# Finishing, normalising and projecting blocks inside the third propagation

### Which function is being tuned?

```python
edge_index = jnp.stack([src, dst])
h = jnp.maximum(_layernorm(x, axis=-1), 0.0)
x = x + _L0_gnn_ref(h, edge_index, L0_gnn_w_i, L0_gnn_w_j)      # attention over edges
h = jnp.maximum(_layernorm(x, axis=-1), 0.0)
x = x + _L1_gnn_ref(h, edge_index)                              # normalised neighbour sum
h = jnp.maximum(_layernorm(x, axis=-1), 0.0)
x = x + _L2_gnn_ref(edge_index, h)       # three propagations; (h0 + h1 + h2 + h3) / 4
h = jnp.maximum(_layernorm(x, axis=-1), 0.0)
x = x + _L3_gnn_ref(h, edge_attr_64, edge_weight, edge_weight_n2, Wq, Wk, Wv, src, dst)

# _L3_gnn_ref, H = 4 heads of D = 16
q_i = jnp.einsum('nhd,hde->nhe', xh, Wq)[idx_i]
k_j = jnp.einsum('nhd,hde->nhe', xh, Wk)[idx_j]
alpha = (q_i * wh * k_j).sum(axis=-1) / jnp.sqrt(d)
alpha = alpha * (pair_mask * phi_r_cut)[:, None]
v_j = jnp.einsum('nhd,hde->nhe', xh, Wv)[idx_j]
out = jax.ops.segment_sum(alpha[..., None] * v_j, idx_i, num_segments=n)
```

### What was edited?

It has two parts. In the third propagation, DVE now finishes each pair of blocks after its window (sum, mean, variance, normalised and rectified), ACT takes the root and copies, and PE transposes and projects the pair to query, key and value in one matmul of 384 columns, one and two windows later. The counts of this propagation are issued by SP, behind its last loads for the scatter, and no longer by ACT; the load of `x` (`tmp`) moves there too. The table now holds keys and values, so the projection with `Wv` at the end goes; instead two whole-array additions of 49 blocks each end the kernel, and the output leaves in two halves. In the ranking stage the 16 matmuls that place a part's slots run in two halves, behind the third and the fourth group of ranks, where they ran together behind the fourth.

```diff
+        def load_counts(eng, p, w, first, last):
+
+            for k in range(first, last):
+                if not (p == 0 and isfirst(w) and k < RINGC):
+                    eng.wait_ge(s_cuse, w * ACH + (p * NW * ACH + k + 1 - RINGC))
+                part = k * CA // HALFB
+                a0 = k * CA - part * HALFB
+                eng.dma_start(cring[:, k % RINGC, :, :],
+                              countfile[part][bass.ds(w, 1), :, a0:a0 + CA, :].rearrange("o s a d -> (o s) a d")
+                              ).then_inc(s_c[k % RINGC], 16)
...
-            sp.wait_ge(s_y, LAST + 1)
+            load_counts(sp, 2, 0, 0, ACH)
+            sp.wait_ge(s_tab, 5 * 32)
+            sp.wait_ge(s_x1, 16)
+            sp.dma_start(tmp, node_rows(xfile)).then_inc(s_xr, 16)
+            with sp.Fori(1, NW) as w:
+                load_counts(sp, 2, w, 0, ACH)
+
+            sp.wait_ge(s_prc, NW)
             tv = node_rows(table[LAST])
             sp.dma_start(tv[:, :, 0:F], tmp).then_inc(s_tab, 16)
             sp.dma_start(tv[:, :, F:2 * F], h_sb).then_inc(s_tab, 16)
+            sp.wait_ge(s_y, LAST + 1)
             sp.wait_ge(s_tab, 32 * (LAST + 1))
...
             sp.wait_ge(s_y, LAST + 2)
-            sp.dma_start(node_rows(out[0:(NBLK - 1) * P, :]), x_sb[:, 0:NBLK - 1, :]).then_inc(s_out, 16)
+            sp.dma_start(node_rows(out[0:half * P, :]), x_sb[:, 0:half, :]).then_inc(s_out, 16)
+            sp.wait_ge(s_y, LAST + 3)
+            sp.dma_start(node_rows(out[half * P:(NBLK - 1) * P, :]), x_sb[:, half:NBLK - 1, :]).then_inc(s_out, 16)
             sp.dma_start(out[(NBLK - 1) * P:N, :], x_sb[0:REST, NBLK - 1, :]).then_inc(s_out, 16)
-            sp.wait_ge(s_out, 32)
+            sp.wait_ge(s_out, 48)
...
-            def into_slots(i, q):
+            def into_slots(i, q, groups):
 
                 n = i * NPART + q
-                pe.wait_ge(s_slot, n + 1)
-                if not (isfirst(i) and q < 2):
-                    pe.wait_ge(s_kept, n * PG - PG)
-                for t in range(PT):
+                if groups[0] == 0:
+                    pe.wait_ge(s_slot, n + 1)
+                    if not (isfirst(i) and q < 2):
+                        pe.wait_ge(s_kept, n * PG - PG)
+                for t in range(groups[0] * JT, groups[-1] * JT + JT):
                     k = t // JT
                     for r in range(2):
                         mm = nc.tensor.matmul(bank[6 + q % 2][:, k * NBLK:k * NBLK + NBLK], hot_slot[:, q % 2, k, :, t % JT],
                                               marked[:, q % 2, r, k, 0:NBLK, t % JT],
                                               start=(t % JT == 0 and r == 0), stop=(t % JT == JT - 1 and r == 1))
-                mm.then_inc(s_placed, 1)
+                if groups[-1] == PG - 1:
+                    mm.then_inc(s_placed, 1)
...
-                    if part_before(i, q, 1):
-                        into_slots(*part_before(i, q, 1))
+                        if k >= PG // 2 and part_before(i, q, 1):
+                            into_slots(*part_before(i, q, 1), range(2 * k - PG, 2 * k - PG + 2))
 
             turns(pe, ITERS, rank_tiles)
-            into_slots(ITERS - 1, NPART - 1)
+            into_slots(ITERS - 1, NPART - 1, range(PG))
...
+            def turn(w, par):
+                pe.wait_ge(s_hn, w + 1)
+                if not isfirst(w):
+                    pe.wait_ge(s_trc, w)
+                nc.tensor.transpose(bank[4][:, 0:P], turned_in[:, par, :], ident[:, :]).then_inc(s_tr, 1)
+
+            def project(w):
+                pe.wait_ge(s_trc, w + 1)
+                if not isfirst(w):
+                    pe.wait_ge(s_prc, w)
+                nc.tensor.matmul(bank[5][:, 0:6 * F], hT[:, :], Wqkv[:, :, :, :].rearrange("p b k f -> p (b k f)"),
+                                 start=True, stop=True).then_inc(s_pr, 1)
+
+            def finish_window(w, par):
+                if not (isinstance(w, int) and w < 2):
+                    project(w - 2)
+                if not isfirst(w):
+                    turn(w - 1, 1 - par)
+
+            pe.wait_ge(s_win, 24 * 16)
...
                 def two_windows(i):
                     for par in range(2):
                         window(p, i * 2 + par, par)
+                        if p == 2:
+                            finish_window(i * 2 + par, par)
 
                 turns(pe, NW // 2, two_windows)
                 if NW % 2:
                     window(p, NW - 1, 0)
-
-            def project(weights, width, n0):
-                def pair(i):
-                    pe.wait_ge(s_two, i + (n0 + 1))
-                    nc.tensor.transpose(bank[0][:, 0:P], two[:, :], ident[:, :]).then_inc(s_tr, 1)
-                    pe.wait_ge(s_trc, i + (n0 + 1))
-                    if n0 > 0 or not isfirst(i):
-                        pe.wait_ge(s_prc, i + n0)
-                    nc.tensor.matmul(bank[1][:, 0:width], hT[:, :], weights, start=True, stop=True).then_inc(s_pr, 1)
-
-                turns(pe, NBLK // 2, pair)
-
-
-            pe.wait_ge(s_win, 24 * 16)
-            project(Wqk[:, :, :, :].rearrange("p b k f -> p (b k f)"), 4 * F, 0)
-
-            pe.wait_ge(s_prc, NBLK // 2)
+                    if p == 2:
+                        finish_window(NW - 1, 0)
+            finish_window(NW, NW % 2)
+            project(NW - 1)
+
+            pe.wait_ge(s_y, LAST + 1)
...
-            project(Wvb[:, :, :].rearrange("p b f -> p (b f)"), 2 * F, NBLK // 2)
...
-                load_counts(p, 0, RINGC, ACH)
-                with act.Fori(1, NW) as w:
-                    load_counts(p, w, 0, ACH)
                 if p < 2:
-                    load_counts(p + 1, 0, 0, RINGC)
-            act.wait_ge(s_tab, 5 * 32)
-            act.dma_start(tmp, node_rows(xfile)).then_inc(s_xr, 16)
-            root(5, slice(1, 2))
-            act.wait_ge(s_m, 1)
-            project(h_sb, 0)
+                    load_counts(act, p, 0, RINGC, ACH)
+                    with act.Fori(1, NW) as w:
+                        load_counts(act, p, w, 0, ACH)
+                if p < 1:
+                    load_counts(act, p + 1, 0, 0, RINGC)
+
+            def projected(w):
+
+                act.wait_ge(s_pr, w + 1)
+                both = bank[5][:, 0:6 * F].rearrange("p (b k f) -> p b k f", b=2, k=3)
+                blocks = bass.ds(w * 2, 2)
+                for k, into in enumerate((q_new, tmp, h_sb)):
+                    a = nc.scalar.copy(into[:, blocks, :], both[:, :, k, :])
+                a.then_inc(s_prc, 1)
+
+            def turned(w):
+                act.wait_ge(s_tr, w + 1)
+                nc.scalar.copy(hT[:, :], bank[4][:, 0:P]).then_inc(s_trc, 1)
+
+            def root_of(w):
+                act.wait_ge(s_v3, w + 1)
+                nc.scalar.activation(var2[:, :], var2[:, :], ACT.Sqrt).then_inc(s_r3, 1)
+
+            def finish_window(w):
+                root_of(w)
+                if not (isinstance(w, int) and w < 2):
+                    projected(w - 2)
+                if not isfirst(w):
+                    turned(w - 1)
+
+            def finish_two(i):
+                for par in range(2):
+                    finish_window(i * 2 + par)
+
+            turns(act, NW // 2, finish_two)
+            if NW % 2:
+                finish_window(NW - 1)
+            projected(NW - 2)
+            turned(NW - 1)
+            projected(NW - 1)
...
-            act.wait_ge(s_accd, 1)
-            project(acc, NBLK // 2)
...
-            for p in range(3):
+            for p in range(2):
...
             v.wait_ge(s_xr, 16)
-            nc.vector.scalar_tensor_tensor(x_sb, h_sb, 0.25, tmp, ALU.mult, ALU.add).then_inc(s_dve, 1)
-            v.wait_ge(s_dve, nth())
-
-
-            layernorm()
+            FSTEPS = 10
+
+            def final_blocks(w, par):
+
+                at = w * FSTEPS
+                blocks = bass.ds(w * 2, 2)
+                one = [bass.ds(w * 2 + h, 1) for h in range(2)]
+                flat = "p b f -> p (b f)"
+                if not isfirst(w):
+                    v.wait_ge(s_hn, w)
+                v.wait_ge(s_cuse, w * ACH + (2 * NW + 1) * ACH)
+                for h in range(2):
+                    a = nc.vector.tensor_reduce(total[:, h, :], bank[2 * par + h][:, 0:XW].rearrange("p (k f) -> p f k", f=F),
+                                                AX.X, ALU.add)
+                a.then_inc(s_l2ev, 1)
+                v.wait_ge(s_l2ev, w + (2 * NW + 1))
+                nc.vector.tensor_tensor(total[:, :, :], total[:, :, :], x_sb[:, blocks, :], ALU.add).then_inc(s_fin, 1)
+                v.wait_ge(s_fin, at + 1)
+                for h in range(2):
+                    here = h_sb[:, one[h], :].rearrange(flat)
+                    nc.vector.scalar_tensor_tensor(here, total[:, h, :], dinv2d[:, one[h]], here, ALU.mult, ALU.add).then_inc(s_fin, 1)
+                v.wait_ge(s_fin, at + 3)
```

(95 more changed lines are left out.)

### What did one profiled run look like?

One profiled execution on the slowest core, in us unless ns is written; L12 is line 12 of the kernel. 1 busy time (PEld: TensorE's weight loads), 2 busy tenths in 40 slices (PEclk: granted clock), 3 DMA queues, 4 the chain that ended last, 5 costly groups with the idle time before them and its releaser, 6 DMA issues.

```text
span 14210.1 us, 349666 instructions
## 1 busy us (share of the span) xinstructions
PE 10696.0 (75%) x110544; PEld 9484.2 (67%) x110545; DVE 8449.5 (59%) x17797; ACT 5033.3 (35%) x16099; POOL 8334.9 (59%) x7913
## 2 busy tenths in 40 slices
PE   5277767799899986998576777866777777777775
PEld 5255555677777766887455555655777777777775
DVE  9777777899999998999211111023444444444443
ACT  0155555688888876998000000001101110111111
POOL 0144444567677675888655553005777777777774
PEclk8699999999999998999899999985555555555555
DMA  9711111244444441111999999972222222222225
GB/s 361 106 34 34 34 34 34 77 153 156 148 158 153 155 146 45 33 32 38 336 388 374 386 387 379 405 284 77 76 76 76 75 76 76 76 75 76 76 76 52
DMA packets 2067669, 2073.05 MB, mean 146 GB/s; under 512 B 1358023, under 2 KB 1599305, under 8 KB 2057164
## 3 DMA queue, kind: packets, MB, share of 16 engines
q1 hardware_dynamic: 1494492, 759.83, 19.7%
q10 hardware_dynamic: 359536, 973.13, 17.8%
q0 software_dynamic: 212992, 332.69, 8.9%
HBM read 1453.81 MB, written 610.89 MB: 145 GB/s over the span
## 4 chain that ended last, share of the span: by engine, by line
PE 23%; DMA 22%; DVE 17%; issue 14%; POOL 13%; DVEq 5%; SPq 5%; ACT 1%; ACTq 1%; POOLq 0%
DMA area<-countfile 16%; POOL area L909 13%; PE bank L1039 5%; PE bank L1023 3%; DVE area L1955 3%; DVEq L1681 3%; PE bank L1041 3%; PE bank L1175 2%; DMA area<-fileA 2%; DVE area L1688 2%; PE bank L1120 2%; DMA area<-table,area 2%; PE bank L1077 2%; PE bank L1158 2%; SPq L608 2%
## 5 line engine op out<-in xcount | busy, mean ns | idle before, releaser
L790 POOL DMA_INDIRECT fileA<-area,posS x3328 | 4354.6, 1308 | 1274.6 <-issue 928.0
L909 POOL DMA_INDIRECT area<-table,area x3328 | 3364.9, 1011 | 1974.1 <-DMA area<-fileA 1009.5
L1120 PE MATMUL bank<-area 128*128 128x128 f16 x28812 | 1968.7, 220 | 776.9 <-DMA area<-countfile 684.3
L1120 PEld LDWEIGHTS bank<-area 128*128 128x128 f16 x28812 | 1623.7, 98 | 1121.9 <-DMA area<-countfile 1053.7
L1175 PE MATMUL bank<-area 128*128 x6656 | 1526.2, 424 | 1094.3 <-DVE area L2112 1093.0
L1175 PEld LDWEIGHTS bank<-area 128*128 128x128 f32 x6656 | 1450.1, 330 | 1158.9 <-issue 1158.9
L1039 PE MATMUL bank<-area 128*128 128x261 f16 x9604 | 1931.6, 279 | 19.6 <-DVE area L1764 10.3
L1329 ACT COPY area<-bank 128x512 f32<-128x512 f32 x832 | 447.1, 589 | 4005.8 <-PE bank L1165 4005.8
L1041 PE MATMUL bank<-area 128*128 128x131 f16 x9604 | 1791.3, 223 | 0.0
L784 POOL COPY posS<-area 128x8 int32 x416 | 188.5, 453 | 2509.2 <-DMA area<-fileB 2508.9
L2101 DVE TENSOR_TENSOR area<-area 128x512 f32<-128x512 f32 x416 | 292.8, 704 | 2106.9 <-DMA area<-table,area 2106.9
(11 more groups left out here) (289 smaller groups left out, 19086.2 us busy)
## 6 DMA issues: line engine op xcount, KB each, us to landing
area<-countfile ACTq DMA_DIRECT2D x2058, 448.0 KB
countfile<-area SPq DMA_DIRECT2D x686, 448.0 KB
fileA<-area SPq DMA_DIRECT2D x64, 1742.0 KB, 40.9
area<-fileA SPq DMA_DIRECT2D x416, 268.0 KB
area<-in_edge_attr SPq DMA_DIRECT2D x1664, 64.0 KB
fileA<-area,posS POOLq DMA_INDIRECT x3328
area<-table,area POOLq DMA_INDIRECT x3328
recB<-fileB SPq DMA_DIRECT2D x1664, 7.0 KB
```

The lines of the kernel that those rows point to most:

```text
L790: pool.indirect_dma_start(fileA, bass.IndirectOffsetOnAxis(ap=posS[:, r, t:t + 1], axis=0), rowA[:, r, t, :], None).then_inc(s_scA[r], 16)
L909: pool.indirect_dma_start(gat[:, q, t, :], None, table[LAST], bass.IndirectOffsetOnAxis(ap=rec[:, q, t, A_IDX:A_IDX + 1].bitcast(I32), axi ...
L1120: mm = nc.tensor.matmul(bank[2 * par + h][:, 0:XW], cring[:, k % RINGC, j, h * P:h * P + P], X2[p % 2][:, a, :, :].rearrange("p k f -> p ( ...
```

### How fast was the old version?

| | |
|---|---|
| time, median of 3 | 14278.38 us (14267.38 to 14279.55) |
| the profiled execution's time | 14211.62 us |
| its span | 14210.1 us |
| its granted clock | 0.825 |
| PE busy | 10696.0 us (75%) |
| DVE busy | 8449.5 us (59%) |
| POOL busy | 8334.9 us (59%) |
| ACT busy | 5033.3 us (35%) |

### What did the forecast say?

VectorE was taken to set the ranking's pace and transfers to fill the propagation; 105 us net around the third propagation plus 74 us at the end made about 180, 14278 - 180 = 14098 us; predicted 14095, range 14030 to 14160 us.

### Faster or slower?

Faster: a run takes 1.3% less time than it did.

| | before | after |
|---|---|---|
| time, median | 14278.97 us (4 runs, 14267.38 to 14280.87) | 14085.58 us (4 runs, 14076.36 to 14102.65) |
| ratio, 95% interval | | 0.9867 (0.9854 to 0.9881) |
| profiled execution, time and span | 14211.62 and 14210.1 us | 14102.65 and 14101.1 us |

The kernel is 1.3% faster, 193 us by the medians and 170 to 208 us by the interval (14278.97 times 0.0119 and times 0.0146). The two profiled executions differ by 109 us only. That of before took less time than any of the four timed ones, and that of after was the slowest of its four, so the spans are not to be subtracted; the stages are.

A forecast was written before the change was run, and what follows sets the result against it.

The forecast's parts named there:

- the two reasons that were given: Serial normalising and projecting move into the third propagation, 105 us net; the end after the last projection shrinks, 74 us.
- 148 us gained in the gap: Between third propagation and pair stage: 163 us of normalising and projecting move into the propagation, 15 us remain.
- 25 us lost, because SyncE issues the counts only behind its last scatter loads, and 8 us for the load of `x`: Third propagation: first window ends near 8738 instead of 8714, 25 us lost; loading `tmp` inside costs about 8 us.
- the prediction's own sum: Start of third propagation: scatter loads issued until about 8720, first window ending near 8738 instead of 8714.
- 10 us for transposes and projections in TensorE's idle time: Third propagation: projection and transpose fit TensorE's 62 idle us of 400, 2.5 us a window; 10 us allowed.
- The three terms together: Third propagation's losses: 25 us for late counts, 8 us for loading `tmp`, 10 us for projection and transpose.
- 74 us gained at the end: Kernel's end: 92 us from the last projection's first copy shrink to about 18, two additions and the last half output.
- 0 for the ranking stage: Ranking stage: VectorE sets the pace, so moving half of the slot matmuls forward neither gains nor loses; 0 counted.
- the strongest way to the other side: Ranking delayed 187 us and third propagation 74 us by TensorE, ending near 14360 us; slower given chance 0.04.
- the first half: Ranking: without slack in VectorE's wait for ranks, eight slot matmuls delay each of 416 parts by 0.45 us, 187 us.
- The second half: Third propagation: TensorE overruns its slack by 1.5 us a window, 74 us.

### Why was the prediction right?

The kernel took 14085.58 us where 14095 us were predicted, and it got faster for the two reasons that were given. The main cause is that normalising and projecting, which ran serially between the third propagation and the gathers, now run inside the propagation, whose transfers set its pace. The gap between the last counts matmul and the first gather fell from 198.8 to 44.9 us, and was 43.9 to 44.9 us in every kernel with the new middle. With the new end alone and the middle left serial the gap was 230.0 us, and the kernel gained 45 us (14230.1 against 14274.92) instead of 193, which leaves 148 us. By the stages, moving the work shortens the gap by 185 us against that kernel (230.0 less 44.9) and lengthens the propagation by 41; with the 12 us that the halved slots cost in the ranking stage that makes 132, within what the intervals of the two ratios allow.

- *"148 us gained in the gap"*: measured 154 (198.8 less 44.9). What was left behind the last window is one pair's chain through VectorE, ScalarE and TensorE and the projection of two pairs, 9.8 us from the end of the counts to the store's issue (9568.8 to 9578.6), less than the 15 us allowed.
- *"25 us lost, because SyncE issues the counts only behind its last scatter loads, and 8 us for the load of `x`"*: the mechanism was right, the first size about right and the second low. After, SyncE's first counts follow its last scatter record by 0.67 us (8765.60 to 8766.27), and TensorE stands for 67.68 us at the start of the propagation and for 15.31 us in its second window, where before it stood for 35.04 us once. With the first counts issued early from ScalarE the third pass was 23 us shorter and kept 18 of the 41 us by which it is longer after; with the load of `x` issued early it was 13 us shorter and kept 28. So the late counts cost 23 to 28 us, and the load 13 to 18. One reading behind the 25 us was off: the last scatter load before went out at 8724.64 and not near 8720, and with that the prediction's own sum gives some 30 us. The page "DMA: Bandwidth & Descriptors" of the Trainium skill, section "Anatomy of one DMA — SWDGE (gpsimd) path", says that "any semaphore wait happens on the issuing sequencer before dispatch". The trace agrees: the ring's buffers were free from the last sums at 8703.32 on, and SyncE's first counts went out at 8766.27, when the scatter loads ahead of them, with their waits for the scatters (14.3 us in five waits between 8700 and 8770), were through.
- *"10 us for transposes and projections in TensorE's idle time"*: measured none. The last 45 windows take 712.7 us after (sums from 8856.33 to 9569.03) and 713.5 us before (8767.64 to 9481.13), although TensorE does a transpose of 0.27 us and a projection of 0.86 us more in each window; the transfers fill the time in both (DMA share 1.03). The three terms together were put at 43 us and are 41 us (865 against a mean of 824 in the three kernels with the old middle, which have 820 to 828). That the sum came out so close is luck: what was allowed for the projection made up for what the load of `x` cost beyond its term.
- *"74 us gained at the end"*: measured 72 (92.2 less 20.5). With the loop over 49 pairs put back after the gathers, the end took 91.9 us again, and that kernel gained 113 us against the 193 of the whole change.
- *"0 for the ranking stage"*: wrong by 12 us, and the step that failed was to take it that slack of TensorE against VectorE's keys makes a reordering on TensorE free. TensorE does wait for the keys as before (101.3 us in 71 waits of a 400 us stretch after, 99.0 us in 74 before), but the stage took 2117.6 to 2120.1 us in five kernels with the slot matmuls in halves and 2106.6 to 2107.8 us in three without, also where the halves were the only edit. The slack of TensorE is an average, and what it gave up is slack of VectorE's wait for the ranks, which comes later. ScalarE's last read of a part's ranks ended typically 1.4 us before VectorE's step on them without the halves and 1.2 us with them. Where TensorE had been granted only 0.50 (1.2 GHz) just before a part's keys, that slack was used up with the halves: VectorE's step then started 0.59 to 0.62 us after its keys instead of 0.49 us, and from the keys to that step VectorE took 220 to 223 us over the stage instead of 210 to 212, some 11 of the 12 us. The clock was also granted in full for less of the time with the halves, 0.92 or 0.93 between 1000 and 2600 us against 0.95 in the three traces without; why is not shown.

The terms measured in the traces make 154 + 72 - 41 - 12 = 173 us. The medians differ by 193 us with an interval of 170 to 208 us, so nothing need be added, and some 20 us are left that the timing does not tell from zero. The two profiles' own spans would have misled: they differ by 109 us, above all because the gathers (4413.1 against 4445.3 us) and the time up to the first keys (612.3 against 632.1 us) happened to be short in the one profile of before. Two other kernels with the old middle had gathers of 4433.4 and 4437.8 us and first keys at 631.0 and 635.3 us.

Of the strongest way to the other side, ranks delayed by 0.45 us in each of 416 parts and TensorE overrunning its slack in the propagation, the first half came in kind and not in size: VectorE did wait for later ranks, but in 57 to 80 parts of 391 and by some 0.13 us, and the stage lost 12 us instead of 187. The second half did not come: the window's time did not move.

### What carries over to other kernels?

Look for serial work between two stages whose inputs become ready piece by piece in the stage before, and ask which engine sets that stage's pace; where it is the transfers, as here, the other engines may finish each piece in their idle time (the windows took 712.7 us after and 713.5 before), and only the last piece's chain is left. When a stream of loads is moved to another queue, read what stands ahead of it in that queue: here 41 of 154 us were given back, most of them (36 by two separate edits) because loads that could have been prefetched stood behind others that waited, and because a large load went out among small ones that were needed at once. A reordering on an engine with slack on average is not free: here the next engine's slack ran out in about one part of six, almost only behind stretches of low clock, and the stage got 12 us longer. Compare stage by stage and over several profiles before a span is explained, since unchanged stages moved by 20 to 30 us between executions.

### What was not expected of the hardware?

The same projection, 384 columns in f32, took 0.86 us for its pair of instructions inside the propagation and 1.65 us behind it. The granted clock was 1.00 in the one stretch (2.4 GHz, with TensorE busy for 87.37 of 100 us) and 0.52, near its lower level (1.2 GHz), in the other:

```profile
9570.00:9610.00 40.00, 3.51 (x5) 1.23 (x5) 11.48 (x15) 2.24 (x12) 0.00 (x0) 0.52 0.65 161
```

In the kernel before the whole serial loop ran at 0.50 (1.2 GHz):

```profile
9546.00:9644.00 98.00, 69.06 (x147) 35.66 (x147) 23.47 (x97) 27.21 (x97) 0.00 (x0) 0.50 0.00 0
```

TensorE was busy there for 69.06 of 98 us in single small matmuls; in the stretch of whole-array normalising ahead of it, 9490 to 9540 us, it had been busy for 0.00 us at the same 0.50. Behind the propagation in the kernel after, the projection of 1.65 us came after a wait of 3.60 us. "TensorE: Matmul & The Clock Gate" of the Trainium skill, Part 1, states that the ratio of the clock gate, as traced, takes only two values, half and full; the stretches here, read at 0.50 and 1.00, agree. So the projections that were moved into the propagation, where the clock is granted in full, also got cheaper: 542 ns against 912 ns for one instruction, by the medians of the kernel after and of the kernel with the serial middle.
